# Expert weights and state set-up moved behind the first table, one Trainium2 core

## What was changed

The loads of w1, w2 and w3 leave the constant loads and are issued after the last quarter of the first table. They go into `wide` and `hid`, buffers of the experts, and no longer into the gather buffers, so the first gather no longer waits for `setup_done`. The splits are made in three parts between the weightings of sample 0 (tiles 1 and 2); the work on the phases goes ahead of tile 1, that on the rotation ahead of tile 3. On TensorE and ScalarE the set-up moves from ahead of A2 to behind the first D2. The order strings are drawn up anew for all engines (their first lines are shown); the pieces in them are the same.

```diff
 ORDER = {
     "pe": (
-        "aaaaaaaaaaaaaaaabbbbbbbbcdehiaaaaaaaallmmlaaaalmmlalamamabblbbbbbbcdlemmlhialmmaalaaltamumvalaaalxam",
+        "aaaaaaaaaaaaaaaabbbbbbbbcdehiaaaalalamamallammalaalmmllamamaalbbbbbbbbcdelmmllthmumvilalxamazJmaJlJa",
...
     "act": (
-        "aaaaaaaaaaaaaaaabcdghaaaaaaaalmmaaaalmmalamamabcdlmmghElmamaaaaltamumaaaalxamJmzJaaBaDJDJDaJlDJmDmDJ",
+        "aaaaaaaaaaaaaaaabcdghaaaaalamamalmamaaalmmlamamaaEbcdlmmglthmumalxamaJmzJaJaBaDJlDJmDJmDJDDJEDJDaJal",
...
     "dve": (
-        "efhjkkmkmnkmmknkmkmnkemkmfnhEjkFGmmknsktumkvmwnkyxzmkmAnJJJIkJJJmIkmJnIEJIFkGksmmJntJuJkJqIvewmkymJn",
+        "efhjkkmkmnkkmmnkkmmnkmkmnEFkGemkmsnfkthumkvmwnjkyxmkzJmAnJJkJIJmJIkmnJEIJFkGJsmkmJntIuJJkqvwImkymJnJ",
...
     "pool": (
-        "eoooooooooooooooooooeoooooosoooowooooooooooosoooweoooosoooooowooooooooosooooowooooooosooooooowooooso",
+        "eooooooooooooooooooooooooeosooowoooooooooooosooowoooosoooooowooooooeoosooowooooooosoooooowooooosoooo",
...
     "sp": (
-        "ppHHppCppCppCppCppCppCppCppCpppppppCCCpCrHppprCpCppCrppCrHrppCppCrppCrpHpCrppCppCrppCrpHpCrppCppCrpp",
+        "ppHHppCppCppCppCppCppCppCppCpppCpCppCppCrHrppCppCrppCrpHpCrppCppCrppCrpHpCrppCppCrppCrpHpCrppCppCrpp",
...
-            (gate_f[0:C, :], gate_w), (gate_f[C:128, :], gate_w), (w3_sb[:], w3.rearrange("e h o -> h e o")),
+            (gate_f[0:C, :], gate_w), (gate_f[C:128, :], gate_w),
...
-        raw_w = [gath[0][:].rearrange("p a b c -> p (a b c)"), gath[1][:].rearrange("p a b c -> p (a b c)")]
+        flat = wide[:].rearrange("p a b -> p (a b)")
+        raw_w = [(0, 0, NE, flat[:, 0:NE * HID]), (1, 0, NE // 2, flat[:, NE * HID:NE * HID * 3 // 2]),
+                 (1, NE // 2, NE, hid[:].rearrange("p a b -> p (a b)")[:, 0:NE // 2 * HID])]
...
-            raw_loads = [(raw_w[n][C * half:C * (half + 1), :].rearrange("c (e h) -> c e h", e=NE),
-                          w.rearrange("e c h -> c e h")) for n, w in enumerate((w1, w2)) for half in range(2)]
+            raw_loads = [(raw[C * half:C * (half + 1), :].rearrange("c (e h) -> c e h", h=HID),
+                          (w1, w2)[which][first:last].rearrange("e c h -> c e h"))
+                         for which, first, last, raw in raw_w for half in range(2)]
+            raw_loads.append((w3_sb[:], w3.rearrange("e h o -> h e o")))
             loads = [(dst, src, const_in) for dst, src in const_loads]
-            loads += [(dst, src, raw_in) for dst, src in raw_loads]
...
                         table_quarter(b, par, args[0])
+                        if b == 0 and args[0] == 3:
+                            for dst, src in raw_loads:
+                                sp.dma_start(dst, src).then_inc(raw_in, 16)
...
-                if k == 0 and b == 0:
-                    pool.wait_ge(setup_done, 1)
...
                         n = SLOTS * b + NE * g + e
+                        if n == 0:
+                            pe.wait_ge(split_v, 2 * len(raw_w))
...
                         n = PAIRS * (NGRP * b + g) + q
+                        if n == 0:
+                            pe.wait_ge(raw_in, 16 * (2 * len(raw_w) + 1))
...
                     elif kind == "D2":
                         j, f = args
+                        if b == 0 and (j, f) == (1, 1):
+                            setup()
...
                             if b == 0:
-                                setup()
+                                pe.wait_ge(const_in, N_CONST)
...
                         copy(samT[:].rearrange("p a b -> p (a b)"), bank_d[:]).then_inc(sam_stored, 1)
+                        if b == 0 and j == 0:
+                            setup()
+                        if b == 0 and j == 1:
+                            setup_state()
...
                     elif kind == "A2":
-                        if b == 0:
-                            setup()
...
-            dve.wait_ge(raw_in, 64)
-
-            for n in range(2):
-                raw = raw_w[n].rearrange("p (e h) -> p e h", e=NE)
-                step(vcopy(w12[:, :, n, 0, :], raw))
-                step(tt(w12[:, :, n, 1, :], raw, w12[:, :, n, 0, :].bitcast(F32), ALU.subtract))
...
-            nc.vector.memset(hid[:, 0, 0:8], 0.0).then_inc(setup_done, 1)
...
+                nc.vector.memset(scaled[0][:, 0:8], 0.0).then_inc(setup_done, 1)
...
+            def split_weights(n):
+
+                which, first, last, raw = raw_w[n]
+                raw = raw.rearrange("p (e h) -> p e h", h=HID)
+                high = w12[:, first:last, which, 0, :]
+                if n == 0:
+                    dve.wait_ge(raw_in, 16 * (2 * len(raw_w) + 1))
+                vcopy(high, raw).then_inc(split_v, 1)
+                dve.wait_ge(split_v, 2 * n + 1)
+                tt(w12[:, first:last, which, 1, :], raw, high.bitcast(F32), ALU.subtract).then_inc(split_v, 1)
...
                     elif kind == "D1":
                         j, f = args
+                        if b == 0:
+                            if (j, f) == (1, 0):
+                                setup_phases()
+                            elif (j, f) == (3, 0):
+                                setup_rot()
+                            elif (j, f) in ((1, 1), (2, 0), (2, 1)):
+                                split_weights(2 * j + f - 3)
```

More of the change, by code:

```diff
@@ L171 @@
+        "BaDJIlDJmDJImDJIDlDJaDJIDJalamaJmalJtaKulvImJmJIlxJJzIJaJalBamDaImDJblDJKDIDJbDlDJmDImtJIulvJbbbbbbJ",
+        "lJImcJmdxeJKIlJzIlJmJmJIBJDlDJDIDlDJmDJKDIDmtJluJIJlvhJiImJmJIaaJxaJKIJzaIJaaJJaaIBJDJDDIDlDJKDJIDlD",
+        "JmtJIumJvlJIJlJamIJmxJKIlJzIlJamJBmJIDaJDlDJIDalDJaDmJDKDItmJuaJlIaJlvIJamJbmbJIbbJbbbbxJcKIlJzIlJdJ",
         "mJIBmDJeDlDJIDJlDmDJKDIDmtJluJIJlvhJiImJmJIaaJxaJKIJzaIJaaJJaaIBJDJDDIDlDJKDJIDlDJmtJIumJvlJIJlJamIJ",
-        "mxJKIlJzIlJamJBmJIDaJDlDJIDalDJaDmJDKDItmJuaJlIaJlvIJamJbmbJIbbJbbbxbJKIlJzIlJcmJdJmBIJDlDJIDeDlDJKD",
@@ L173 @@
[L173 to L177, removed]
@@ L178 @@
-        "mbJIbbJbbbxbJcKIlJzIlJdJmJIBmDJlDJIDeDlDJmDJKDIDmtJluJIJlvhJiImJmJIaaJxaJKIJzaIJaaJJaaIBJDJDDIDlDJKD",
-        "JIDlDJmtJIumJvlJIJlJamIJmxJKIlJzIlJamJBmJIDaJDlDJIDalDJaDmJDKDItmJuaJlIaJlvIJamJbmbJIbbJbbbbxJcKIlJz",
-        "IlJdJmJIBmDJeDlDJIDJlDmDJKDIDmtJluJIJlvhJiImJmJIaaJxaJaKIJzIaJaJaJaIBJDJDDIDlDJKDJIDlDJItmuJmJvlJIJl",
+        "mxJKIlJzIlJamJBmJIDaJDlDJIDalDJaDmJDKDItmJuaJlIaJlvIJamJbmbJIbbJbbbxbJcKIlJzIlJdJmBJmIDJlDJIDeDlDJmD",
+        "JKDIDmtJluJIJlvhJiImJmJIaaJxaJKIJzaIJaJaJaaIBJDJDDIDlDJKDJIDlDJItmuJmJvlJIJlJamIJmxJKIlJzIlJamJBmJID",
@@ new lines @@
+        "aJDlDJIDalDJaDmJDKDItmJuaJlIaJlvIJamJbmbJIbbJbbbbxJcKIlJzIlJdJmJIBmDJeDlDJIDlDJmDJKDIDmtJluJIJlvhJiI",
+        "mJmJIaaJxaJKIJzaIJaaJJaaIBJDJDDIDlDJKDJIDlDJItmuJmJvlJIJlJamIJmxJKIlJzIlJamJBmJIDaJDlDJIDalDJaDmJDKD",
+        "ItmJuaJlIaJlvIJamJbmbJIbbJbbbbxJcKIlJzIlJdJmJIBmDJeDlDJIDJlDmDJKDIDmtJluJIJlvhJiImJImJaaJxaJKIJzaIJa",
+        "aJJaaIBJDJDDIDlDJKDJIDlDJmtJIumJvlJIJlamJIJmxJKIlJzIlJamJBmJIDaJDlDJIDalDJaDmJDKDItmJuaJlIaJlvIJamJb",
+        "mbJIbbJbbbbxJcKIlJzIlJdJmJIBmDJeDlDJIDJlDmDJKDIDmtJluJIJlvhJiImJmJIaaJxaJKIJzaIJaaJJaaIBJDJDDIDlDJKD",
@@ L181 @@
+        "JIDlDJmtJIumJvlJIJlamJIJmxJKIlJzIlJamJBmJIDaJDlDJIDaJDlDaJDmKDItmJuaJlIaJlvIJamJbmbJIbbJbbbxbJcKIlJz",
+        "IlJdJmBJmIDJlDJIDeDlDJmDJKDIDmtJluJIJlvhJiImJmJIaaJxaJKIJzaIJaaJJaaIBJDJDDIDlDJKDJIDlDJmtJIumJvlJIJl",
         "JamIJmxJKIlJzIlJamJBmJIDaJDlDJIDalDJaDmJDKDItmJuaJlIaJlvIJamJbmbJIbbJbbbxbJcKIlJzIlJdJmBJmIDJlDJIDeD",
-        "lDJmDJKDIDmtJluJIJlvhJiImJmJIaaJxaJKIJzaIJaaJJaaIBJDJDDIDlDJKDJIDlDJmtJIumJvlJIJlJamIJmxJKIlJzIlJamJ",
+        "lDJmDJKDIDmtJluJIJlvhJiImJmJIaaJxaJaKIJzIaJaJaJaIBJDJDDIDlDJKDJIDlDJmtJIumJvlJIJlamJIJmxJKIlJzIlJamJ",
@@ L188 @@
-        "lDJKDJIDlDJItmuJmJvlJIJlamJIJmxJKIlJzIlJamJBmJIDaJDlDJIDalDJaDmJDKDItmJuaJlIaJlvIJamJbmbJIbbJbbbxbJc",
-        "KIlJzIlJdJmBJmIDJlDJIDeDlDJmDJKDIDmtJluJIJlvhJiImJmJIaaJxaJKIJzaIJaJaJaaIBJDJDDIDlDJKDJIDlDJmtJIumJv",
+        "vhJiImJmJIaaJxaJKIJzaIJaaJJaaIBJDJDDIDlDJKDJIDlDJItmuJmJvlJIJlJamIJmxJKIlJzIlJamJBmJIDaJDlDJIDaJDlDa",
+        "JDmKDItmJuaJlIaJlvIJamJbmbJIbbJbbbxbJcKIlJzIlJdJmBJmIDJlDJIDeDlDJmDJKDIDmtJluJIJlvhJiImJImJaaJxaJaKI",
+        "JzIaJaJaJaIBJDJDDIDlDJKDJIDlDJmtJIumJvlJIJlamJIJmxJKIlJzIlJamJBmJIDaJDlDJIDalDJaDmJDKDItmJuaJlIaJlvI",
@@ L190 @@
+        "JamJbmbJIbbJbbbxbJcKIlJzIlJdJmBJmIDJlDJIDeDlDJmDJKDIDmtJluJIJlvhJiImJmJIaaJxaJKIJzaIJaJaJaaIBJDJDDID",
+        "lDJKDJIDlDJItmuJmJvlJIJlamJIJmxJKIlJzIlJamJBmJIDaJDlDJIDaJDlDaJDmKDItmJuaJlIaJlvIJamJbmbJIbbJbbbbxJc",
+        "KIlJzIlJdJmBJmIDJlDJIDeDlDJmDJKDIDmtJluJIJlvhJiImJImJaaJxaJKIJzaIJaaJJaaIBJDJDDIDlDJKDJIDlDJmtJIumJv",
         "lJIJlamJIJmxJKIlJzIlJamJBmJIDaJDlDJIDalDJaDmJDKDItmJuaJlIaJlvIJamJbmbJIbbJbbbxbJcKIlJzIlJdJmBJmIDJlD",
-        "JIDeDlDJmDJKDIDmtJluJIJlvhJiImJmJIaaJxaJKIJzaIJaaJJaaIBJDJDDIDlDJKDJIDlDJItmuJmJvlJIJlamJIJmxJKIlJzI",
+        "JIDeDlDJmDJKDIDmtJluJIJlvhJiImJmJIaaJxaJKIJzaIJaaJJaaIBJDJDDIDlDJKDJIDlDJmtJIumJvlJIJlamJIJmxJKIlJzI",
@@ L205 @@
[L205 to L209, removed]
```

(99 more changed lines are left out.)

34 lines of the change are left out of this document (4 added, 30 removed).

## The computation

```python
# 1. tokeniser: 1024 grid points of a 128x128 map, 8 sampling points each
q_feat = bilinear_sample(feature_map, ref)
queries = q_feat @ W_q.T
h = gelu(layer_norm(q_feat @ W_o1 + b_o1, ln_g, ln_b))
off = (h @ W_o2 + b_o2) * 4.0
sampled = bilinear_sample(feature_map, ref + off * scale)     # four corners per point
keys, values = sampled @ W_k.T, sampled @ W_v.T
h = attention(queries, keys, values)                          # 8 heads, 8 points
h = concatenate([h, txt], axis=1)                             # 1152 tokens, 64 channels
# 2. recurrence over axis 0 (the 16 samples), as a complex state per token and channel
h = h + linear_recurrence(layernorm(h), nu_log, theta_log, B_w, C_w, d_vec, gamma_log)
# 3. experts: all 16 are computed, the two best are mixed
x = layernorm(h)
hidden = silu(x @ w1[e]) * (x @ w2[e])                        # 64 -> 128, for each e
h = h + sum_e dispatch[e] * (hidden @ w3[e])                  # 128 -> 64
```

## Baseline

| | |
|---|---|
| median of the timed runs | 2227.41 us |
| profiled execution: time | 2234.98 us |
| profiled execution: span | 2233.2 us, mean granted clock 0.972 |
| TensorE matmul busy | 2042.9 us (91%) |
| TensorE weight load busy | 1544.3 us (69%) |
| VectorE busy | 1842.9 us (83%) |
| ScalarE busy | 1121.3 us (50%) |
| GpSimd busy | 1453.0 us (65%) |
| DMA | 346.58 MB, mean 155 GB/s |

### Its profile

How to read it: one execution, slowest core, us unless ns; L and a number is a source line. 1 busy time by engine, 2 the same in 40 slices (tenths; PEclk the granted TensorE clock), 3 DMA queues, 4 the chain that set the end, 5 groups by cost and what they waited for, 6 DMA issues and landing times.

```text
span 2233.2 us, 42161 instructions
## 1 busy us (share of the span) xinstructions
PE 2042.9 (91%) x13857; PEld 1544.3 (69%) x13857; DVE 1842.9 (83%) x4580; ACT 1121.3 (50%) x2472; POOL 1453.0 (65%) x1657
## 2 busy tenths in 40 slices
PE   2468899999999999999999999999999999999989
PEld 1356677767677777767677776767777676777655
DVE  1336898989889898989989898998988899898886
ACT  1225455555555555555555555555545555544443
POOL 0378888577675758767575776857576785758600
PEclk9768999999999999999999999999999999999999
DMA  8787656366663647666464666646466665522200
GB/s 194 212 237 190 188 143 198 96 188 190 168 175 115 193 122 202 179 174 192 119 186 110 196 176 174 197 132 177 112 187 171 181 195 145 165 81 79 59 3 6
DMA packets 363271, 346.58 MB, mean 155 GB/s; under 512 B 49456, under 2 KB 313776, under 8 KB 362928
## 3 DMA queue, kind: packets, MB, share of 16 engines
q1 hardware_dynamic: 313904, 209.60, 34.8%
q0 software_dynamic: 49152, 134.28, 20.3%
HBM read 205.90 MB, written 137.89 MB: 154 GB/s over the span
## 4 chain that ended last, share of the span: by engine, by line
PE 78%; DVE 12%; issue 7%; ACT 2%; DMA 1%; POOL 1%; DVEq 0%; POOLq 0%; SPq 0%; ACTq 0%
PE bank_h L650 12%; PE bank_o L659 12%; PE bank_h L651 10%; PE bank_d L750 10%; PE bank_d L740 10%; PE bank_z L669 5%; PE bank_p L686 4%; PE bank_a L762 4%; DVE hid L1025 2%; PE bank_p L705 2%; DVE v_sb L1160 2%; DVE v_sb L1153 2%; PE bank_a L775 2%; PE bank_p L704 1%; PE bank_p L710 1%
## 5 line engine op out<-in xcount | busy, mean ns | idle before, releaser
L596 POOL DMA_INDIRECT gath<-table,idx x1024 | 1122.1, 1096 | 278.3 <-issue 238.6
L650 PE MATMUL bank_h<-xsplit,w 128*128 128x384 f32 x1536 | 589.6, 384 | 13.4 <-DVE hid L1025 12.4
L651 PE MATMUL bank_h<-xsplit,w 128*128 128x384 f32 x1536 | 521.0, 339 | 0.0
L834 ACT ACTIVATE silu<-bank_h 128x384 f32<-128x384 f32 x768 | 382.3, 498 | 262.1 <-PE bank_h L651 250.4
L1025 DVE TENSOR_TENSOR hid<-silu,bank_h 128x384 f32<-128x384 f32 x768 | 415.9, 549 | 58.1 <-ACT silu L834 51.7
L650 PEld LDWEIGHTS bank_h<-xsplit,w 128*128 128x128 f32 x1536 | 293.0, 191 | 113.0 <-issue 66.5
L1125 DVE TENSOR_TENSOR wsam<-gath,cw 128x1024 f32<-128x1024 f32 x256 | 312.9, 1222 | 43.9 <-PE bank_d L740 23.5
L659 PE MATMUL bank_o<-hid,w_sb 128*64 128x384 f32 x1536 | 335.2, 515 | 14.5 <-DVE scaled L1032 13.2
L616 POOL TENSOR_TENSOR lns<-lns,neghalf 128x3 f32<-128x3 f32 x96 | 88.7, 924 | 336.9 <-DVE lns L1004 335.5
L651 PEld LDWEIGHTS bank_h<-xsplit,w 128*128 128x128 f32 x1536 | 293.9, 191 | 3.2
L740 PE MATMUL bank_d<-eye,wsam 128*128 128x128 f32 x2048 | 278.1, 280 | 15.3 <-DVE wsam L1125 13.6
(11 more groups left out here) (157 smaller groups left out, 2559.8 us busy)
## 6 DMA issues: line engine op xcount, KB each, us to landing
table<-pixmaj SPq DMA_DIRECT2D x80, 1024.0 KB, 10.3
xin<-x_dram SPq DMA_DIRECT2D x256, 256.0 KB
table<-pixmaj SPq DMA_DIRECT2D x32, 960.0 KB
table<-pixmaj SPq DMA_DIRECT2D x16, 1088.0 KB
gath<-table,idx POOLq DMA_INDIRECT x1024
out_dram<-ob SPq DMA_DIRECT2D x48, 96.0 KB, 6.7
gath<-w_dram SPq DMA_DIRECT2D x4, 512.0 KB, 9.0
interp_sb<-interp_dram SPq DMA_DIRECT2D x1, 1024.0 KB, 5.0
```

The source lines that it names most:

```text
L596: pool.indirect_dma_start(out=gath[buf][:, p, :, :].rearrange("p a c -> p (a c)"), out_offset=None, in_=table[par], in_offset=bass.Indirec ...
L650: mm(bank[:, 0:GC], w12[:, e, which, 0, :], xsplit[gp][:], start=True, stop=False)
L651: mm(bank[:, 0:GC], w12[:, e, which, 1, :], xsplit[gp][:], start=False, stop=True).then_inc(ready, 1)
L834: nc.scalar.activation(silu[e % 2][:], bank_h[r][:, 0:GC], ACT.Silu).then_inc(silu_done, 1)
```

## A guess before measuring

The prediction took the kernel as bound by TensorE, busy almost without a break once two samples overlap, so only a shorter head gains: 2227.4 - 13 (head) + 4 (work moved behind) = 2218 us, range 2209 to 2225.

## Timing with the edit

Run time stayed within half a per cent, down by 0.39%.

The changed kernel takes 2220.36 us in the median of nine runs (2218.01 to 2225.86), the kernel before 2228.99 us (2225.82 to 2234.56, nine runs on the same chip): a ratio of 0.9961, 95% interval 0.9947 to 0.9975, so 8.6 us less.

A forecast was written before the change was run, and what follows sets the result against it.

The forecast's parts named there:

- the gain of the head: Ahead of the steady stretch: first gather starts near 79 us instead of 92.19 us, minus 13 us.
- The planes come 9 us earlier: Head, transposes of sample 0: without 2.62 MB of expert weights in the queue, input planes come 9 to 14 us earlier; 9 taken.
- The 4.1 us wait for the set-up of the state goes whole: Head, before the interpolation: TensorE's 4.10 us wait for the set-up of the state disappears entirely.
- 4 us are put back for the VectorE work in the first sampling: First sample's sampling: splits (7.0 us), phases (3 us) and two ScalarE table loads land partly on the chain; plus 4 us.
- The weights land in the gap of the queue between the table and the first gathers: Queue between the table's end and first gathers: the moved weight loads fill idle time; no cost put in the sum.
- The reordered strings do the same work: 0: Steady stretch: the reordered stretch does the same work, so its time changes by 0 us.
- The rival: First gathers and sample 1's planes: weights collide there, VectorE work comes on top, head's saving lost; 2233 us; slower given 0.05.

## Review

### Why the prediction was right, and which terms were mis-sized

The forecast was 2218 us, 9 us less, with a range of 2209 to 2225 us; 2220.36 us was measured, 8.6 us less. The main cause was named, and it is the main cause of the 8.6 us: the head ahead of the steady stretch becomes shorter because the expert weights no longer stand in the queue ahead of the planes of sample 0. With the weight loads alone put back there, the kernel took 14 us more, give or take 4 us (ratio to the kernel before 1.0024, where the changed kernel has 0.9961), and the first gather started at 89.2 us instead of 75.6 us. That the sum came within 3 us of the measured time is in part luck: the gain of the head was put too low (13 us where 16.6 us were measured at the first gather), and against it the weights that meet the first gathers were put at nothing (some 2 us). The rest of the way from 16.6 us to 8.6 us is not accounted for by runs that are clear of noise.

- *The planes come 9 us earlier.* They came 12 us earlier: the last map store of sample 0 ends at 56.65 us instead of 68.71 us. The forecast divided 2.62 MB by a rate, got 9 to 14 us, and took the low end on the ground that part of the stretch waits for transposes. The runs bear out the middle of its range. In the queue it looks like this: before, the four loads of w1 and w2 took 6.72 us merely to be issued, and the planes of the fifth unit were issued at 39.74 us; after, at 28.13 us. Whether the issuing or the bytes held them back, no run tells apart.
- *The 4.1 us wait for the set-up of the state goes whole.* It did, for 3.7 us: the interpolation follows the last map store by 0.15 us instead of 3.83 us. With the set-up alone put back, the first gather came 3.6 us later and the kernel took 5.3 us more, give or take 4 us. Together these two terms are 15.7 us of the 16.6 us at the first gather, where 13 us were forecast.
- *4 us are put back for the VectorE work in the first sampling.* Not settled. Without the splits the kernel took 3.6 us less, which is not clear of noise; in its trace the last weighting of sample 0 came 1.9 us earlier, but the span was the same within 0.2 us. Much of the 7.0 us fills time in which VectorE would wait for gathers, up to 4.60 us at once. That room was then used up: a second copy of the splits, 7.0 us more, cost 5.3 us, and 6.4 us at the last weighting of sample 0. The phases and ScalarE's table loads, the rest of the 4 us, were never taken away alone.
- *The weights land in the gap of the queue between the table and the first gathers.* Only in part: the first weighting follows the first gather by 10.1 us, where it was 8.4 us before the change. With the loads one quarter of a table later it followed by 8.1 us, but the first split then waited 10.30 us for the weights and the kernel took 7.8 us more than the changed one. So of the three places tried this is the best, at a price of some 2 us at the first weighting.
- *The reordered strings do the same work: 0.* The same work is not the same time, and this is the step that failed, though not in the changed code. The redrawn strings in the code of before made it 5.4 us slower (ratio 1.0024, interval 1.0012 to 1.0036). In the changed code they are worth nothing that can be measured, as forecast: with the strings of before it took 0.9964 of the kernel before, with the redrawn ones 0.9961. So the two halves do not simply add. Taken code first, the change is 8.0 us for the code and 0.6 us for the strings; taken strings first, it is a loss of 5.4 us and then 14 us for the code.

The rival, that the weights collide with the gathers and planes behind them and all is lost again (2233 us), did not come true: the collision is there, but it costs some 2 us at the first weighting and not the whole gain.

What stays open is why the strings fit one code and not the other. The profiled runs, one of each kernel, show this much. The code of before with redrawn strings has 2034.2 us of busy matmuls and 200.9 us without (span 2235.1 us), with its own strings 2042.9 us and 190.3 us; the redrawn ones save busy time, in part because less of it is at half clock (80 to 200 us: granted clock 0.74 against 0.64), and lose more in waits. Some of these waits can be placed, between 80 and 250 us; with the redrawn strings and then with its own:

```profile
PE bank_d L740 <- DVE wsam L1125: 27.1, 10, 5.8
```

```profile
PE bank_d L740 <- DVE wsam L1125: 11.9, 7, 4.1
```

TensorE waits 15 us more for weighted samples, and VectorE 31.1 us for gathers instead of 15.6 us. But in the changed code the redrawn strings raise the same two waits almost as much (30.5 against 15.7 us, 21.9 against 10.2 us) and cost nothing, so this alone is not the answer. Nor is it shown where, with the old strings, the code's 16.1 us at the first gather shrink to 8.0 us in the timed runs. The traces do not show them shrink so far: 12.6 us at the last weighting of sample 0, 15.3 us at that of the last sample, and spans 15.7 us apart; but here the profiled run of before was slow for its kernel by 4 to 8 us, and the other fast for its own by 3 us.

### What to carry to other kernels

Loads that are needed late should not stand in a queue ahead of loads that the first engine waits for, even where the queue is not full on average; put them behind the last transfer of the critical chain, but early enough to land before the first piece that reads them (one quarter of a table later cost 7.8 us here). A delay that is left at the end of the first sample, ahead of the saturated stretch, passes to the end for the most part: with the weight loads put back in the head it was 11.2 us at the last weighting of the first sample and 11.3 us in the span, with the splits done twice 6.4 and 6.2 us, with the set-up put back ahead, the smallest, 4.5 and 2.1 us. Work moved into the waits behind the head is cheap only up to the size of those waits, so sum the waits first. Test a change of code and a redrawn static order apart: each can hide what the other is worth.
